# Routing operands moved to PSUM, a bias folded into the residual, and a reordered prologue in a fused Mamba and mixture-of-experts kernel

**Trace summary.** One profiled execution on the slowest core, in us unless ns is written; L12 is line 12 of the kernel. 1 busy time (PEld: TensorE's weight loads), 2 busy tenths in 40 slices (PEclk: granted clock), 3 DMA queues, 4 the chain that ended last, 5 costly groups with the idle time before them and its releaser, 6 DMA issues. The chain is left out here.

```text
span 1800.8 us, 23446 instructions
## 1 busy us (share of the span) xinstructions
PE 1505.3 (84%) x6298; PEld 984.0 (55%) x6299; DVE 1216.7 (68%) x1450; ACT 943.9 (52%) x2320; POOL 1235.2 (69%) x726
## 2 busy tenths in 40 slices
PE   3477898889799799789789798661799999999997
PEld 1122344444344354354354354431799999999996
DVE  2299899899899899899899899502333333333332
ACT  1364686576676676776775775431233333333332
POOL 0187798889889889879969979523355555555553
PEclk9588999899899899899899999785899999999998
DMA  3310500600600600600600500422822332232222
GB/s 120 131 69 0 224 1 1 235 12 12 235 12 12 235 12 12 234 12 12 233 13 12 223 12 12 167 79 59 254 55 54 58 55 53 53 58 53 55 53 36
DMA packets 62762, 145.24 MB, mean 81 GB/s; under 512 B 11526, under 2 KB 43680, under 8 KB 54392
## 3 DMA queue, kind: packets, MB, share of 16 engines
q1 hardware_dynamic: 42600, 108.20, 16.3%
q0 software_dynamic: 20112, 36.46, 9.7%
HBM read 121.85 MB, written 23.84 MB: 81 GB/s over the span
## 5 line engine op out<-in xcount | busy, mean ns | idle before, releaser
L553 POOL TENSOR_TENSOR bx<-u,wide 128x1024 f32<-128x1024 f32 x256 | 600.0, 2354 | 104.5 <-DVE ss L1209 58.3
L1001 PE MATMUL ysum<-hc,ident 128*128 128x512 f32 x832 | 430.6, 648 | 87.3 <-DVE yg L1109 53.7
L1209 DVE TENSOR_TENSOR_SCAN ss<-ss,bx 128x1024 f32<-128x1024 f32 x208 | 476.1, 2289 | 35.1 <-POOL bx L553 25.1
L1464 ACT ACTIVATE hidden<-up,b 128x128 f32<-128x128 f32 x568 | 177.3, 363 | 375.0 <-PE up L1490 375.0
L1001 PEld LDWEIGHTS ysum<-hc,ident 128*128 128x128 f32 x832 | 161.9, 205 | 292.4 <-issue 194.9
L1433 POOL DMA_INDIRECT out<-result,tokens x71 | 166.3, 2343 | 197.7 <-DVE result L1554 187.8
L816 ACT ACTIVATE ss<-dt,a_neg 128x512 f32<-128x512 f32 x256 | 176.0, 687 | 230.5 <-DVE hc L1224 199.1
L1490 PEld LDWEIGHTS up<-rows_t,w 128*128 128x128 f32 x2272 | 267.1, 194 | 4.5 <-DVE tokens L1531 1.0
L1490 PE MATMUL up<-rows_t,w 128*128 128x128 f32 x2272 | 267.5, 277 | 0.6 <-DVE tokens L1531 0.6
L1224 DVE TENSOR_TENSOR hc<-ss,wide 128x1024 f32<-128x1024 f32 x208 | 253.4, 1218 | 14.2 <-PE ysum L1001 6.6
L1504 PE MATMUL down<-w_all,hidden 128*128 x1136 | 257.0, 380 | 0.0
(11 more groups left out here) (162 smaller groups left out, 1841.6 us busy)
## 6 DMA issues: line engine op xcount, KB each, us to landing
wide<-bc SPq DMA_DIRECT2D x64, 1024.0 KB, 8.6
rows<-region POOLq DMA_DIRECT2D x71, 129.0 KB, 3.5
wide<-in_w SPq DMA_DIRECT2D x8, 1024.0 KB, 11.2
w_all<-in_w SPq DMA_DIRECT2D x8, 1024.0 KB, 7.3
f<-in_x SPq DMA_DIRECT2D x8, 512.0 KB, 11.1
x<-in_x SPq DMA_DIRECT2D x8, 512.0 KB, 3.6
mod_row<-mod_rows SPq DMA_DIRECT2D x8, 512.0 KB, 4.3
out<-x SPq DMA_DIRECT2D x8, 512.0 KB, 11.7
```

The lines of the kernel that those rows point to most:

```text
L553: nc.gpsimd.tensor_tensor(bx[:, q % NBX, :, :], u[:, j, :].unsqueeze(1).to_broadcast([P, 2, L]), b_bc[:, st:st + 2, :], ALU.mult).then_inc ...
L1001: nc.tensor.matmul(ysum[:, :], ident[:, :], state, start=(st == 0), stop=(st == DS - 1)).then_inc(y_summed, 1)
L1209: nc.vector.tensor_tensor_scan(flat(states), flat(decays), flat(bx[:, q % NBX, :, :]), 0.0, ALU.mult, ALU.add).then_inc(scan_done, 1)
L1464: last = nc.scalar.activation(hidden[par][:, m, :], up[c][:, (m % 2) * ROWS:(m % 2 + 1) * ROWS], ACT.Relu, bias=b1[par][:, m:m + 1])
```

**Starting point.**

- time, median of 3 runs: 1801.44 us (1801.34 to 1803.48)
- profiled execution: 1802.48 us, its span 1800.8 us
- busy share PE, VectorE (DVE), ScalarE (ACT), GpSimd (POOL): 84%, 68%, 52%, 69%
- mean granted TensorE clock: 0.916 of full speed

**Computes.**

```python
def ln(x, w, b): ...                    # layer norm over 256
mod = (silu(c) @ wmod).reshape(8, 6, 1, -1)
sa, ca, ga, sb, cb, gb = (mod[:, k] for k in range(6))     # ga, gb kept at least 0.25 in size
h = layernorm(x) * (1 + ca) + sa
xs, z = split(h @ in_proj_w.T)                              # 512 and 512 columns
xs = silu(causal_conv4(xs) + conv_b)
dt_r, Bm, Cm = split(xs @ x_proj_w.T)                       # 16, 16, 16
dt = softplus(dt_r @ dt_proj_w.T + dt_proj_b)
# for each of 512 channels and 16 states, over 512 steps:
#   s = exp(dt * A) * s + dt * Bm * xs ;  y = sum over states of s * Cm
y = (y + D * xs) * silu(z)
h1 = ln(y @ out_proj_w.T + h, ln1_w, ln1_b)
f = leaky_relu(h1 @ ffn_w1.T + ffn_b1) @ ffn_w2.T + ffn_b2
x = x + ga * ln(f + h1, ln2_w, ln2_b)
h = layernorm(x) * (1 + cb) + sb
idx = top_2(softmax(h @ gate_w + gate_b))
x = x + gb * sum_over_idx(relu(h @ w1[e] + b1[e]) @ w2[e] + b2[e])
```

**Patch.** Four things are changed. (1) In the routing on VectorE, `top_f`, a second copy of `pick2`, `slot_f` and `slot_s` lie in an unused part of a PSUM bank, so that the instructions that used SBUF alone have a PSUM operand; writing the token numbers moves to GpSimd (`number_rows`) and their stepping to ScalarE (`move_numbers`); `ranks_taken` comes at the end of the routing. (2) The bias of the second feed-forward product, a matmul with one row for each quarter, is added to the bias of a second copy of the normalized rows that serves as the residual (`residual2`). (3) The prologue loads first what the first `front` needs and waits for that alone; the first row projects into four PSUM banks without waiting for the convolution, and its silu is split in halves; the modulation rows of the later stages are made in the next pass. (4) All places are new.

```diff
-                sp.dma_start(w_mod, t["wmod"].rearrange("(k p) n -> p k n", p=P)).then_inc(mod_in, 16)
+                sp.dma_start(cond_t, t["cond_t"].rearrange("(k p) b -> p k b", p=P)).then_inc(cond_in, 16)
                 load_x(0)
+                sp.dma_start(w_mod_first, w_mod[:, :, 0:L]).then_inc(mod_in, 16)
+                sp.dma_start(ident[:, :], t["ident"]).then_inc(ident_in, 16)
                 for dst, src in (
-                    (w_in[:, :, :], t["in_proj_t"].rearrange("(k p) n -> p k n", p=P)),
+                    (w_in[:, :, 0:DI], in_proj[:, :, 0:DI]),
...
+                    sp.dma_start(dst, src).then_inc(front_in, 16)
+                for dst, src in (
+                    (w_mod_rest[0], w_mod[:, 0, L:6 * DM]),
+                    (w_mod_rest[1], w_mod[:, 1, L:6 * DM]),
+                    (w_in[:, :, DI:2 * DI], in_proj[:, :, DI:2 * DI]),
...
+        def x_bank(s, j):
+            if isinstance(s, int) and s == 0:
+                return (fp[:, :], ss[0][:, 0, :], ss[0][:, 1, :], ss[1][:, 0, :])[j]
+            return fp[:, :]
...
+            def number_rows(s):
+                wait(pool, scattered, 16 * 2 * TT * s)
+                wait_apart(pool, numbers_moved, 2 * s, pool_set)
+                for k in range(2):
+                    last = nc.gpsimd.tensor_copy(h3[:, :, DM + k].bitcast(U32), token_no[:, k, :])
+                last.then_inc(numbered, 1)
...
+            def decay_rates():
+                act.wait_ge(front_in, 16 * NFRONT)
...
+                nc.scalar.preload_act_table_set("silu_and_others")
+
+            def slope_bias():
                 act.wait_ge(loaded, 16 * NW)
...
+            def first_silu():
+                act.wait_ge(conv_done, 2)
+                nc.scalar.activation(xs[:, 0:2, :], xs[:, 0:2, :], ACT.Silu, bias=0.0).then_inc(xs_ready, 1)
...
+            def residual2(f):
+                def step(s):
+                    if f == 0:
+                        act.wait_ge(h2_ready, FT * (s + 1))
+                    nc.scalar.activation(h2_res[:, f, :], bp[f][:, :], ACT.Identity, scale=ln1_w[:, f:f + 1],
+                                         bias=ln1_f2_b[:, f:f + 1]).then_inc(res2_ready, 1)
+                return step
...
+            def move_numbers(s):
+                for k, step in enumerate((float(L), 1.0)):
+                    act.wait_ge(numbered, s + 1)
+                    nc.scalar.activation(token_no[:, k, :], token_no[:, k, :], ACT.Identity, bias=step).then_inc(numbers_moved, 1)
...
-                pe.wait_ge(loaded, 16 * NW)
+                pe.wait_ge(ident_in, 16)
...
-                    if j >= 1:
+                    if j == 0 and isinstance(s, int) and s == 0:
+                        pe.wait_ge(front_in, 16 * NFRONT)
+                    elif j >= 1 and not (isinstance(s, int) and s == 0):
                         pe.wait_ge(conv_done, JT * s + j)
-                    in_proj(fp[:, :], j * P).then_inc(xin_full, 1)
+                    in_proj(x_bank(s, j), j * P).then_inc(xin_full, 1)
...
-                    if half == 0:
-                        pe.wait_ge(xs_ready, s + 1)
+                    pe.wait_ge(xs_ready, 2 * s + half + 1)
...
-                    nc.tensor.matmul(o, ones[0:1, :], f2_b[0:1, :], start=True, stop=False)
...
-                    front={19: [turn_x(0)], 21: [turn_x(1)], 24: [first_only(modulation_rows)], 25: [x_in(0)], 34: [x_in(1)], 39: [x_in(2)],
+                    front={25: [turn_x(0)], 26: [turn_x(1)], 32: [x_in(0)], 34: [x_in(1)], 37: [x_in(2)], 41: [x_in(3)], 47: [x_proj(0), x_proj(1)],
...
+                    gates={0: [first_only(modulation_rows)], 1: [dt_proj(2)], 3: [dt_proj(3)], 10: [z_in(0)], 13: [z_in(1)], 15: [z_in(2)],
...
-                    tail={0: [turn_h3], 1: [gate], 2: [rank]},
+                    tail={0: [turn_h3, gate], 1: [rank]},
...
+            spare = [bp[0][:, k * TT * NE:(k + 1) * TT * NE].rearrange("p (q e) -> p q e", q=TT) for k in range(2, 6)]
+            top_f, pick2_again, slot_f = spare[0:3]
+            slot_s = bp[0][:, 6 * TT * NE:6 * TT * NE + 2 * TT].rearrange("p (k q) -> p k q", k=2)
...
-                for k, pick in enumerate((pick1, pick2)):
+                for k, pick in ((0, pick1[:, :, :]), (1, pick2[:, :, :]), (1, pick2_again)):
...
-                for k in range(2):
-                    nc.vector.tensor_copy(h3[:, :, DM + k].bitcast(U32), token_no[:, k, :])
...
-                nc.vector.tensor_scalar(token_no[:, 0, :], token_no[:, 0, :], float(L), None, ALU.add)
-                nc.vector.tensor_scalar(token_no[:, 1, :], token_no[:, 1, :], 1.0, None, ALU.add).then_inc(slots_ready, 1)
+                nc.vector.tensor_copy(slot_i[:, :, :], slot_s).then_inc(ranks_taken, 1)
...
-                    front=spread(((10, 12, 13, 14, 16), norm_x), (29, [first_only(row_parts)]), (33, conv(0)), ((42, 44, 45), conv(1)),
-                                 ((48, 48, 48), conv(2)), ((50, 50, 50), conv(3)), (61, [add_dt(0)])),
-                    gates=spread((2, [add_dt(1)]), (6, [add_dt(2)]), (13, [add_dt(3)]), (20, [read_y(0)]), (35, [read_y(1)]), (54, [read_y(2)])),
-                    back=spread((0, [read_y(3)]), (28, [leaky(0)]), (32, [leaky(1)]), (35, [leaky(2)]), (38, [leaky(3)])),
-                    tail=spread(((4, 4, 4), top2), ((5, 5, 9, 17), slots)),
+                    front=spread(((14, 18, 18, 18, 19), norm_x), ((38, 38, 38), conv(0)), ((42, 44, 44), conv(1)), ((46, 48, 48), conv(2)),
+                                 ((50, 50, 50), conv(3)), (61, [add_dt(0)])),
+                    gates=spread((5, [first_only(row_parts)]), (3, [add_dt(1)]), (5, [add_dt(2)]), (8, [add_dt(3)]), (20, [read_y(0)]),
+                                 (34, [read_y(1)]), (52, [read_y(2)])),
+                    back=spread((0, [read_y(3)]), (33, [leaky(0)]), (34, [leaky(1)]), (37, [leaky(2)]), (37, [leaky(3)])),
+                    tail=spread(((4, 4, 4), top2), ((4, 4, 5, 5), slots)),
```

More of the change, by code:

```diff
@@ L248, in scan_program @@
         mod_full = sem("mod_full")
+        row_full = sem("row_full")
+        cond_in = sem("cond_in")
         mod_copied = sem("mod_copied")
@@ L317, in scan_program, with turn_bank @@
         tap_own = sem("tap_own")
-        NW = 26
+        NFRONT, NW = 7, 21
         block = ctx.enter_context(nc.Block())
+        def x_bank(s, j):
+            if isinstance(s, int) and s == 0:
+                return (fp[:, :], ss[0][:, 0, :], ss[0][:, 1, :], ss[1][:, 0, :])[j]
+            return fp[:, :]
+        def turn_bank(s, f):
+            return ss[1][:, 1, :] if isinstance(s, int) and s == 0 and f == 1 else fp[:, :]
         def first_only(step):
@@ L410, in store_rows, with pads_stored @@
                 sp.dma_start(d["pads"], pad_rows).then_inc(inits_stored, 16)
-                sp.wait_ge(inits_stored, 32)
+            def pads_stored():
+                sp.wait_ge(inits_stored, 48)
+            def store_rows():
+                sp.wait_ge(rows_ready, 1)
+                sp.dma_start(d["mod_rows"], row8).then_inc(rows_stored, 16)
+                sp.dma_start(d["gate_rows"][0:B, :], gate8).then_inc(rows_stored, 16)
+                sp.wait_ge(rows_stored, 32)
             def store_bc(s):
@@ L453, in _ @@
             program(sp, prelude,
-                    front={1: [next_x], 40: [first_only(store_rows)], 51: [store_bc], 55: [load_bc(0)], 56: [load_bc(1)], 60: [load_bc(2)], 62: [load_bc(3)]},
-                    gates={}, back={13: [load_res]}, tail={2: [store_x1]}, scan=lambda s, n: None, scans_over=load_w1)
+                    front={1: [next_x], 51: [first_only(pads_stored), store_bc], 55: [load_bc(0)], 56: [load_bc(1)], 60: [load_bc(2)], 62: [load_bc(3)]},
+                    gates={20: [first_only(store_rows)]}, back={13: [load_res]}, tail={2: [store_x1]}, scan=lambda s, n: None, scans_over=load_w1)
             sp.wait_ge(ends_ready, 1)
@@ L534, in step @@
                     if q == 0:
-                        wait_apart(pool, slots_ready, s + 1, pool_set)
+                        number_rows(s)
+                        wait_apart(pool, numbered, s + 1, pool_set)
+                        wait_apart(pool, ranks_taken, s + 1, pool_set)
                     for k in range(2):
@@ L565, in _ @@
             program(pool, prelude,
[L566 to L570, removed]
+                    front={27: [offset("x")], 63: [times_dt(0)]},
+                    gates={6: [times_dt(1)], 7: [times_dt(2)], 29: [times_dt(3)], 57: [gate_y(0), gate_y(1)], 59: [gate_y(2)]},
+                    back={3: [gate_y(3)], 18: [offset("1")], 39: [shift_x], 53: [offset("2")], 54: [scale_n2], 55: [residual], 61: [offset("3")],
+                          63: [scale_n3, shift_n3]},
+                    tail={19: [scatter(0)], 26: [scatter(1)], 36: [scatter(2)], 37: [scatter(3)]},
                     scan=products)
@@ L581, in prelude @@
                 nc.scalar.preload_act_table_set("natural_log_exp_and_others")
```

(58 more changed lines are left out.)

109 lines of the change are left out of this document (56 added, 53 removed).

**Effect.** Change in run time: -2.9%.

| | before | after |
|---|---|---|
| time, median | 1801.69 us | 1750.07 us (1747.57 to 1750.96) |
| ratio | | 0.9709, 95% interval 0.9692 to 0.9726 |
| profiled execution, its span | 1802.48 us, 1800.8 us | 1750.1 us, 1748.5 us |
| busy share PE, VectorE, ScalarE, GpSimd | 84%, 68%, 52%, 69% | 85%, 68%, 55%, 70% |

The kernel became 2.9% faster. The timeline of the changed kernel's first 62 us answers to the earlier trace rows; its columns are the same.

The account below looks back on a forecast made before the run. It took a serial prologue chain to set the scans' start and VectorE, the busiest side, to bound the scan loop. From 1801 us it took 25 us (prologue, net) and 20 us (routing, net): about 1756 us, range 1733 to 1780.

Parts of the forecast that it names:

- 30 us earlier: Prologue: scans start about 30 us earlier; 25 us net after the modulation rows' cost.
- 16 us until the first projection: Prologue: waiting only for early loads, without the modulation rows, puts the first projection at about 18 us, 16 us earlier.
- 4 us for the split silu: Prologue: the split silu and projection may give 4 us more, an estimate.
- The second term: Prologue, first row's later projections: four banks remove three waits of 3.4 us for the convolution, about 10 us.
- 5 us in the first pass of scans: First scan pass: the modulation rows moved there cost VectorE about 5 us.
- let 28 us come of it: Routing on VectorE: PSUM operands bring compares and products to about 0.2 us; some 4 us a row, 7 rows, 28 us.
- The step that credited the loop's gain in the whole change to these operands: Scan loop, where VectorE is busiest: faster routing with PSUM operands shortens the loop, 28 us, 20 us net after losses.
- 8 us on open waits for the ranks: Routing: steps stand back to back, so VectorE waits openly for TensorE's ranks; with other new places 8 us lost.
- the sum of 45 us: Whole kernel: the forecast gain, 25 us net from the earlier scan start and 20 us net from the routing.
- 15 us net: Scan loop: the routing's 20 us net less about 5 us for the modulation rows in the first pass.

Follow-up runs that it names:

- The kernel with the new places and a ScalarE body of 266 instructions: Changed kernel, new places kept, with the bias matmul and the token numbers as in the kernel before; 1755.95 us, ratio 0.9727.
- a body of 268: Changed kernel, new places kept, with only the token numbers back on VectorE and the bias left in the residual; 1758.10 us, ratio 0.9762.

**Why the prediction was right, and where it was not.**

The main cause of the 51.6 us is the prologue: the first scan starts 36.6 us earlier, at 48.0 instead of 84.6 us, and most of this passes to the end. When the new prologue was added to the kernel that had only the new routing operands, the scans began 37.0 us earlier and the time fell from 1775.2 to 1744.6 us, by 30.6 us; 5.4 us of the difference are in the loop, which now holds the modulation rows. When in the changed kernel the first row's projections were put back into one bank, and the small projection behind the whole silu, the scans began 18.3 us later and the kernel took 15.7 us more. The rest is 10.6 us in the scan loop and 5.1 us behind it.

**The prologue.** The prediction made it 30 us earlier, out of 16 us until the first projection, 10 us of waits between the projections and 4 us for the split silu. Measured are 14.9 us (34.21 to 19.36 us), 15.7 us from there to the end of the convolution (29.2 to 13.5 us) and 6.1 us from there to the first `dt` (13.6 to 7.6 us). The second term was mis-sized: it counted TensorE's three waits, and what left the chain was more. Before, projection, scaling and convolution followed one another, in rounds of 7.1 us: 3.75 us of projection and 3.37 us of waiting. With four banks the projections run ahead, and VectorE does its four convolutions in 9.0 us without a pause (23.86 to 32.85 us), one in 2.3 us; so each of three rounds lost almost 4.9 us and not 3.4 us. The second and the last projection of the kernel before:

```profile
42.16 3.75 PE L879 MATMUL fp<-h_t,w_in 128*128 128x512 f32 x4 [5.97 <-DVE xs L1093]
...
56.41 3.75 PE L879 MATMUL fp<-h_t,w_in 128*128 128x512 f32 x4 [3.37 <-DVE xs L1093]
```

A part of that is TensorE's clock. The three later projections, each behind a pause of 3.4 us or more, took 3.75 us with a granted clock of 0.50, the lower of its levels (1.2 GHz); the first, right behind 6.6 us of modulation matmuls, took 1.98 us with 1.00 granted (2.4 GHz). At that pace the three would have been some 5 us shorter in all, an estimate from these two figures. In the changed kernel three in a row took 5.31 us with 1.00 granted; the first now took 3.59 us, though the row shows 1.00 there as well, so the granted clock does not account for that one.

**The modulation rows.** They were put at 5 us in the first pass of scans. With the operands and the prologue alone the loop is 1041.4 us, with the operands alone 1036.0 us: 5.4 us, and the first pass is 127.8 instead of 121.3 us.

**The routing operands.** The prediction took the compares and products on SBUF to be slow, saw that a PSUM operand would bring them to about 0.2 us, and let 28 us come of it, 4 us in each of 7 rows. Only six routings lie under scans, the last two come behind them; there VectorE's compares, products, casts and token-number steps went from 37.0 to 5.2 us, 5.3 us a row, so that two errors nearly met. In the kernel before, this edit alone, with its routing steps closed up, gave time too: the compares fell from 1240 to 184 ns, VectorE's busy time in the loop by 22.2 us, the loop from 1062.2 to 1036.0 us, the time to 1775.2 us. The trace of the kernel before shows two compares that lasted 4.58 us and ended within 0.1 us of the second of two GpSimd products. The Trainium skill, in "SBUF — State Buffer" (section "SBUF: two separate sides"), calls VectorE and GpSimd's shared port pair an exclusive lock that whichever of the two starts first holds "for the whole instruction", with VectorE instructions of two SBUF inputs among those that need it; by that rule a compare in SBUF waits for the end of a GpSimd instruction that is under way, and the trace agrees.

**Where it failed.** The step that credited the loop's gain in the whole change to these operands is not borne out. With the four routing tiles put back to SBUF the changed kernel took 1750.6 us, against 1750.1 us, with compares of 188 ns. The new places let GpSimd stand idle during the routing (36.6 us in five rows, waiting for a `dt` that VectorE adds after it), and without a GpSimd instruction there is nothing to wait for. The new places and the operands cure the same wait, and either is enough for the compares and products; with the operands in PSUM, old and new places gave 1751.3 and 1750.1 us.

**What was taken back.** The operands alone gave the loop 26.2 us and the modulation rows took 5.4 us of that, but the loop became only 10.6 us shorter; 10.2 us are gone, of which the prediction had put 8 us on open waits for the ranks. VectorE has 4.0 us less to do in the changed kernel's loop than with the operands and the prologue alone (966.0 and 970.0 us), and stands still 14.2 us longer. Waits for ranks and logits are there: 19.5 us in five rows, 9.9 us before and 10.3 us with the operands and the prologue alone. Not foreseen was ScalarE's share. The bias copies and the token numbers make its loop body longer, 270 instructions against 265, and from 268 on instructions are loaded in every turn of the loop, and its first work after each of the three jumps back comes 4 to 5 us late (the gaps); with 265 and 266 it comes 0.1 us late. In the changed kernel VectorE waited 2.1, 2.5 and 2.8 us before the scans there, with the operands and the prologue alone 0.5, 0.5 and 0.8 us. The Trainium skill, in "Runtime: NRT & Kernel Launch" (section "Instruction fetch mechanics"), says that a taken branch whose target is outside the part of the program that is held on the chip waits for a DMA to fetch it. The traces agree in that the gaps come and go with the loads, and a load falls into each of the three gaps, with 268 and with 270 instructions; the loads are of 8 KB (11 packets, 0.09 MB), where that section has blocks of 16 KiB; the other instruction queue of this trace moves 16 KB at a time (20 packets, 0.33 MB).

The kernel before with only the operands and the new prologue took 1744.6 us, less than the whole change. So the bias copies, the token numbers and the places together seem to cost some 5 us; the times do not overlap (1743.8 to 1746.6 and 1747.6 to 1751.0 us), but the intervals of the two ratios do, by a little.

**The end.** The 5.1 us behind the last scan were not in the sum. Of them 3.1 us separate the changed kernel (648.9 us) from the one with the operands and the prologue alone (652.0 us), where the bias is still a matmul and the second feed-forward products behind the loop take 12.0 us instead of 9.0 us; the kernel before had 654.0 us and 13.7 us. So the sum of 45 us was 7 us short, which lies within the range, and it was near by luck in part: a prologue put too low and an end left out met a loop put too high, as 15 us net were forecast there and 10.6 us came.

**What stays open.** How the 10.2 us divide between the gaps, the waits for TensorE's routing and the bias copies was not settled. The kernel with the new places and a ScalarE body of 266 instructions had no gaps and took 1756 us, but it does not answer this: a step that advances its token numbers, back on VectorE and in SBUF, stood beside GpSimd's products and took 2.0 us in each row instead of 0.16 us, and VectorE worked 12.6 us longer, mostly for it. New places with short ScalarE code and without such a step on VectorE were not run. With the same step on VectorE, a body of 268 with its gaps and the bias copies made the loop 2.6 us longer than one of 266, in one execution of each, so the gaps may cost less than their length; the runs with new places scatter by up to 10 us. That the loads are ScalarE's is concluded from the lengths of the bodies and from the loads in its gaps; the rows of the queue name no engine. Whether the limit between 266 and 268 moves with a larger shift than 20 instructions was not tried.

**What to carry to other kernels.**

Before a wait is engineered away, look at what else in the same change removes it: two cures of one wait do not add, and only undoing each of them by itself shows it. Before a step is moved, or put back for an experiment, look at what the other engines do at its new place: here the same small step on VectorE took 0.16 us with GpSimd idle and 2.0 us with GpSimd working. A serial prologue is worth most of its length at the end (30.6 of 37.0 us), and its pauses may cost more than their own time, since TensorE's work between them ran at the lower clock (3.75 us at 0.50 granted, 1.98 us at 1.00). When instructions are moved to an engine with time to spare, look at the first instruction behind a loop's jump: here 268 or 270 instructions in ScalarE's body, instead of 265 or 266, brought a gap of 4 to 5 us in each turn on that engine.

**What the runs showed of the hardware.**

- VectorE's 128x32 compares in SBUF took 188 ns with GpSimd idle and 1240 ns on average with GpSimd working; a cast of 128x4 took 700 ns on average with the routing closed up, and 159 ns in the kernel before, where it came later and, in the row at 636.7 us, fell into a pause of GpSimd.
- A step of 128x4 with its one input and its output in SBUF took 1.99 to 2.00 us in six of six rows when it began 0.4 us into a GpSimd product, and ended 0.03 us behind that product's end; it took 0.16 us in the kernel where it began behind the product's end.
- A ScalarE loop body of 268 or 270 instructions loaded instructions in every turn and began 3.9 to 4.9 us late after the jump; bodies of 265 and 266 did neither. Twenty instructions ahead of the loop changed nothing in that.
- Four 512-column projection matmuls took 3.75 us at a granted clock of 0.50, and twelve in a row 5.31 us at 1.00.
